# Another order of the same operations on all five engines of an attention and feed-forward kernel

**Profile.** The page is one execution under the profiler, slowest core; times in us unless marked ns, Lnnn a source line. Parts: engine busy times, 40 slices in busy tenths (PEclk is TensorE's granted clock), DMA queues, the critical chain, the costliest instruction groups (busy, mean ns, idle before and its releaser), DMA issues.

```text
span 1830.1 us, 65462 instructions
## 1 busy us (share of the span) xinstructions
PE 1629.2 (89%) x25744; PEld 1356.2 (74%) x25744; DVE 1312.3 (72%) x2750; ACT 1289.8 (70%) x2550; POOL 1242.6 (68%) x1213
## 2 busy tenths in 40 slices
PE   3898899899989989998999899899989998998995
PEld 3677777777777777777777777777777777777774
DVE  5587777677777777676777677777777777776761
ACT  2576777777677767776777677777777777776772
POOL 3387677776667866676877677777767776776751
PEclk9799999999999999999999999999999999999996
DMA  4112111112211111111111311111311111111111
GB/s 128 41 27 52 28 28 43 39 28 86 54 28 28 39 42 52 63 42 41 28 28 44 96 28 31 51 29 28 99 40 28 28 49 33 28 43 40 28 44 32
DMA packets 90059, 79.78 MB, mean 44 GB/s; under 512 B 65562, under 2 KB 76830, under 8 KB 88990
## 3 DMA queue, kind: packets, MB, share of 16 engines
q1 hardware_dynamic: 89758, 75.60, 15.2%
HBM read 17.91 MB, written 1.05 MB: 10 GB/s over the span
## 4 chain that ended last, share of the span: by engine, by line
PE 52%; SPq 20%; DMA 9%; ACT 9%; issue 8%; DVE 2%; POOL 0%; ACTq 0%; DVEq 0%; POOLq 0%
PE bank L1053 43%; DMA vb<-v 9%; PE bank L1162 5%; SPq L330 5%; SPq L329 4%; SPq L332 4%; SPq L331 3%; PE bank L1192 3%; ACT L682 2%; ACT pz L662 2%; SPq L358 2%; ACT v L612 2%; SPq L357 1%; ACT sq L601 1%; ACT gt L682 1%
## 5 line engine op out<-in xcount | busy, mean ns | idle before, releaser
L440 POOL TENSOR_TENSOR rot<-t 128x512 f32<-128x512 f32 x384 | 488.5, 1278 | 146.4 <-DVE t L879 146.3
L449 POOL TENSOR_TENSOR rot<-rot,rnorm 128x512 f32<-128x512 f32 x384 | 397.3, 1046 | 193.5 <-DVE rnorm L905 193.5
L1053 PE MATMUL bank<-w_hi,x_hi 128*128 128x512 f32 x576 | 273.5, 475 | 34.0 <-issue 28.9
L601 ACT ACTIVATE sq<-bank 128x512 f32<-128x512 f32 x384 | 229.4, 598 | 87.9 <-PE bank L1053 78.0
L888 DVE TENSOR_REDUCE n<-sq 128x8 f32<-128x512 f32 x384 | 256.5, 678 | 42.0 <-ACT sq L601 41.8
L875 DVE TENSOR_TENSOR t<-bank,rtab 128x512 f32<-128x512 f32 x384 | 260.8, 679 | 10.1 <-ACT sq L601 5.1
L879 DVE TENSOR_TENSOR t<-bank,rtab 128x512 f32<-128x512 f32 x384 | 261.4, 681 | 0.0
L662 ACT ACTIVATE pz<-bank 64x512 f32<-64x512 f32 x384 | 225.8, 588 | 42.6 <-PE bank L1192 37.9
L612 ACT ACTIVATE v<-bank 128x512 f32<-128x512 f32 x192 | 115.2, 600 | 188.1 <-DMA vb<-v 186.4
L1162 PE MATMUL bank<-ident,rot 128*128 128x128 f32 x1536 | 240.2, 279 | 2.5 <-ACT kt L625 1.4
L1053 PEld LDWEIGHTS bank<-kt,qt 64*32 64x32 f32 x12288 | 193.2, 112 | 60.1 <-issue 60.1
(11 more groups left out here) (88 smaller groups left out, 2853.6 us busy)
## 6 DMA issues: line engine op xcount, KB each, us to landing
vb<-v SPq DMA_DIRECT2D x96, 384.0 KB, 3.7
w_new<-in_Wqkv SPq DMA_DIRECT2D x6, 1536.0 KB, 7.9
vb<-v SPq DMA_DIRECT2D x48, 128.0 KB, 2.3
w_o<-in_Wo SPq DMA_DIRECT2D x6, 512.0 KB
xin<-x_tok SPq DMA_DIRECT2D x48, 64.0 KB, 2.1
xs<-x_tok SPq DMA_DIRECT2D x48, 64.0 KB, 2.0
xin<-x_tok SPq DMA_DIRECT2D x48, 56.0 KB, 3.0
xs<-x_tok SPq DMA_DIRECT2D x48, 56.0 KB, 2.0
```

The costliest lines, as they stand in the source:

```text
L440: g.tensor_tensor(rot[:, i * CH:(i + 1) * CH], t1[:, b:b + CH], t2[:, b:b + CH], ALU.add)\
L449: g.tensor_tensor(c, c, over(r, CHH, DH), ALU.mult).then_inc(s_sc[i], 1)
L601: a.activation(sq[:, (i % 2) * CH:(i % 2 + 1) * CH], pQ[QK_BANK[i]][:, :], ACT.Square)\
L1053: return t.matmul(o, l, r, start=start, stop=stop, skip_group_check=True)
```

**Timings so far.**

- time, median of 3 executions: 1829.64 us (1821.0 to 1832.6)
- profiled execution, its own time: 1831.91 us
- span of the profiled execution: 1830.1 us
- busy: PE, PEld, DVE, ACT, POOL: 89%, 74%, 72%, 70%, 68%
- mean granted clock of TensorE: 0.967
- chain that ended last, by engine: PE 52%, SPq 20%, DMA 9%, ACT 9%, issue 8%, DVE 2%
- chain, DMA by line: vb<-v 9%

**Task.**

```python
def local_attention(q, k, v):          # w = 32, nw = n // 32
    ...
    bk2, bv2 = (look(bk), look(bv))    # each window sees itself and the one before
    ...
    sim = jnp.einsum('bhwie,bhwje->bhwij', bq, bk2) * QK_SCALE
    sim = jnp.where(mask, -jnp.finfo(sim.dtype).max, sim)
    attn = jax.nn.softmax(sim, -1)
    out = jnp.einsum('bhwij,bhwje->bhwie', attn, bv2)
...
def attn_layer(x, Wqkv, qs, ksc, Wo):
    qkv = x @ Wqkv                     # 128 -> 3 * 1024
    q, k, v = jnp.split(qkv, 3, -1)
    ...
    q = l2norm(q) * qs
    k = l2norm(k) * ksc
    q = q * cos * scale + rotate_half(q) * sin * scale
    k = k * cos * inv + rotate_half(k) * sin * inv
    out = local_attention(q, k, v)
    return out @ Wo                    # 1024 -> 128
def ffn_layer(x, g, bln, W1, b1, W2, b2):
    ...
    xn = (x - mu) / jnp.sqrt(var + 1e-05) * g + bln
    hg = xn @ W1 + b1                  # 128 -> 2 * 341
    a, gate = jnp.split(hg, 2, -1)
    return a * jax.nn.gelu(gate, approximate=False) @ W2 + b2
for i in range(DEPTH):                 # DEPTH = 6
    x = attn_layer(shift_tokens(x), Wqkv[i], q_scale[i], k_scale[i], Wo[i]) + x
    x = ffn_layer(shift_tokens(x), ln_g[i], ln_b[i], W1[i], b1[i], W2[i], b2[i]) + x
```

**Change tried.** The same functions are called as often as before, in another order in the `iteration` of all five engines (POOL's new list is left out here, as are the removed lines of ACT, DVE and TensorE, which stand in the kernel above). Two lists of bank numbers change, and with them the `freed(...)` waits. In some lists a block's step number moves by one, so that block runs an iteration earlier or later against its neighbours.

```diff
@@ -52,7 +52,7 @@
 DEEP = 4
-QK_BANK, V_BANK = (1, 2, 1, 2, 0, 2, 0, 1), (2, 0, 0, 1)
+QK_BANK, V_BANK = (2, 0, 1, 2, 0, 2, 0, 2), (1, 0, 1, 1)
@@ -368,16 +368,16 @@
             sp.wait_ge(s_zero, 2)
 
             def iteration(n):
+                if live(n - 5):
+                    later_weights(n - 5)
+                if live(n - 3):
+                    copy_v1(n - 3)
+                if live(n - 1):
+                    load_x(n - 1)
+                if live(n - 3):
+                    copy_v0(n - 3)
                 if live(n - 4):
-                    later_weights(n - 4)
-                if live(n - 2):
-                    copy_v1(n - 2)
-                if live(n):
-                    load_x(n)
-                if live(n - 3):
-                    load_xs(n - 3)
-                if live(n - 2):
-                    copy_v0(n - 2)
+                    load_xs(n - 4)
 
             for n in range(STEPS + DEEP):
                 iteration(n)
@@ -688,91 +685,91 @@
 
             def iteration(n):
                 if live(n - 2):
...
+                    exps(n - 2, 3)
+                if live(n - 1):
+                    copy_v(n - 1, 0)
+                if live(n):
+                    take_x(n)
+                if live(n - 2):
+                    take_o(n - 2, 0)
+                if live(n - 1):
+                    copy_v(n - 1, 1)
                 if live(n - 4):
                     gelu(n - 4, 0)
...
+                if live(n):
+                    square(n, 0)
...
+                if live(n - 1):
+                    copy_v(n - 1, 3)
+                    next_hi(n - 1, 5)
+                if live(n):
+                    half_square(n, 0)
+                    square(n, 5)
+                    next_hi(n, 1)
+                if live(n - 1):
+                    take_p(n - 1, 0)
+                if live(n - 2):
+                    take_o(n - 2, 3)
+                if live(n - 1):
+                    copy_v(n - 1, 2)
+                    next_hi(n - 1, 4)
+                if live(n):
+                    square(n, 6)
+                    next_hi(n, 2)
+                    take_qk(n, 1)
+                if live(n - 1):
+                    exps(n - 1, 2)
+                if live(n):
+                    square(n, 7)
...
@@ -960,84 +957,79 @@
                 d.tensor_tensor(o, pF[:, 0:LEN], o, ALU.add).then_inc(s_xready, 1)
 
             def iteration(n):
...
                 if live(n - 2):
                     reciprocals(n - 2, 2)
+                    less_max(n - 2, 3)
+                if live(n):
+                    rest(n)
+                if live(n - 1):
+                    maxima(n - 1, 0)
+                if live(n - 2):
+                    sums(n - 2, 3)
+                    reciprocals(n - 2, 3)
                 if live(n - 4):
                     gated(n - 4, 0)
...
+                if live(n - 1):
+                    less_max(n - 1, 0)
+                if live(n):
+                    squares(n, 0)
+                    rotate(n, 0)
+                    squares(n, 1)
+                    rotate(n, 1)
+                    rotate(n, 2)
                 if live(n - 4):
                     gated(n - 4, 1)
...
+                if live(n):
+                    squares(n, 2)
                 if live(n - 3):
                     stats(n - 3)
+                if live(n):
+                    squares(n, 3)
+                if live(n - 1):
+                    maxima(n - 1, 1)
+                if live(n - 3):
                     moments(n - 3)
...
+                if live(n):
+                    rotate(n, 3)
...
@@ -1243,117 +1235,123 @@
                 last.then_inc(s_down, 1)
 
             def iteration(n):
...
+                if live(n - 1):
+                    freed((s_qte[7], 1, n - 2, 1), (s_xl, 1, n - 1, 1))
+                    turn_qk(n - 1, 1)
                 if live(n - 2):
                     freed((s_sub, 4, n - 2, 3))
                     scores(n - 2, 3)
...
+                if live(n - 4):
+                    freed((s_xready, 1, n - 5, 1))
+                    turn_normal(n - 4)
+                if live(n - 1):
+                    freed((s_qte[1], 1, n - 1, 1))
                     turn_qk(n - 1, 3)
                 if live(n - 3):
                     freed((s_ot, 4, n - 3, 4))
                     project_out(n - 3, 1)
+                if live(n - 1):
+                    freed((s_qte[3], 1, n - 1, 1))
+                    turn_qk(n - 1, 0)
+                if live(n - 2):
+                    freed((s_pte, 8, n - 2, 2))
+                    turn_p(n - 2, 1)
+                if live(n - 1):
+                    freed((s_rot, 8, n - 1, 7))
+                    project_v(n - 1, 1)
+                    freed((s_qte[0], 1, n - 1, 1))
+                    turn_qk(n - 1, 2)
+                if live(n - 2):
+                    freed((s_mid, TILES, n - 3, 2))
+                    values(n - 2, 0)
+                if live(n - 1):
+                    freed((s_qte[2], 1, n - 1, 1))
+                    turn_qk(n - 1, 4)
+                    freed((s_v[2], 1, n - 2, 1), (s_rot, 8, n - 1, 3))
+                    project_v(n - 1, 0)
+                if live(n - 4):
+                    freed((s_xg, 1, n - 4, 1))
+                    hidden(n - 4, 0)
+                if live(n):
+                    freed((s_qte[4], 1, n - 1, 1))
+                    take_in(n)
+                if live(n - 1):
+                    freed((s_sub, 4, n - 2, 4))
+                    scores(n - 1, 0)
+                if live(n - 2):
+                    freed((s_pte, 8, n - 2, 4))
+                    turn_p(n - 2, 2)
+                if live(n):
+                    freed((s_rot, 8, n - 1, 8))
+                    project(n, 0)
+                if live(n - 2):
+                    freed((s_ot, 4, n - 2, 1))
+                    values(n - 2, 1)
+                if live(n):
+                    freed((s_v[1], 1, n - 1, 1))
+                    project(n, 1)
+                if live(n - 1):
+                    freed((s_xl, 1, n, 1), (s_qte[4], 1, n - 1, 1))
+                    turn_qk(n - 1, 5)
+                if live(n):
+                    freed((s_v[0], 1, n - 1, 1))
+                    project(n, 2)
                 if live(n - 4):
                     freed((s_hm, HCH, n - 4, 1))
                     hidden(n - 4, 1)
                 if live(n - 1):
...
+                    freed((s_sub, 4, n - 1, 1))
+                    scores(n - 1, 1)
+                if live(n):
+                    freed((s_rot, 8, n, 1))
+                    project(n, 3)
+                if live(n - 1):
+                    freed((s_qte[5], 1, n - 1, 1))
+                    turn_qk(n - 1, 6)
                 if live(n - 2):
                     freed((s_ot, 4, n - 2, 2))
                     values(n - 2, 2)
                     freed((s_pte, 8, n - 2, 6))
                     turn_p(n - 2, 3)
...
+                if live(n - 4):
+                    freed((s_hm, HCH, n - 4, 2))
+                    hidden(n - 4, 2)
+                if live(n):
+                    freed((s_rot, 8, n, 2))
+                    project(n, 4)
+                if live(n - 1):
                     freed((s_qte[6], 1, n - 1, 1))
                     turn_qk(n - 1, 7)
...
+                if live(n - 2):
+                    freed((s_ot, 4, n - 2, 3))
+                    project_out(n - 2, 0)
+                if live(n - 4):
+                    freed((s_hm, HCH, n - 4, 3))
+                    down(n - 4)
+                if live(n - 1):
+                    freed((s_rot, 8, n, 3), (s_v[0], 1, n - 1, 1))
+                    project_v(n - 1, 3)
+                if live(n):
+                    freed((s_rot, 8, n, 4))
+                    project(n, 5)
+                if live(n - 1):
+                    freed((s_sub, 4, n - 1, 2))
+                    scores(n - 1, 2)
+                if live(n):
+                    freed((s_rot, 8, n, 5))
+                    project(n, 6)
+                if live(n - 1):
+                    freed((s_pte, 8, n - 2, 8))
+                    turn_p(n - 1, 0)
+                if live(n - 2):
+                    freed((s_mid, TILES, n - 2, 1))
+                    values(n - 2, 3)
+                if live(n - 1):
+                    freed((s_v[3], 1, n - 1, 1))
+                    project_v(n - 1, 2)
+                if live(n):
+                    freed((s_rot, 8, n, 6))
+                    project(n, 7)
 
             for n in range(STEPS + DEEP):
                 iteration(n)
```

More of the change, by code:

```diff
@@ L477, in iteration @@
             def iteration(n):
[L478 to L486, removed]
                 if live(n - 4):
                     deviation(n - 4)
+                if live(n - 1):
+                    add(n - 1, 3)
                 if live(n - 2):
-                    add(n - 2, 7)
-                    scale(n - 2, 5)
@@ L492, in iteration @@
[L492 to L499, removed]
```

(244 more changed lines are left out.)

31 lines of the change are left out of this document (removed).

**Outcome.** The kernel now needs 7.9% less time.

| | before | after |
|---|---|---|
| time, median | 1829.54 us (1821.0 to 1832.6) | 1682.91 us (1679.42 to 1690.31) |
| ratio after / before, 95% interval | | 0.9211 (0.9166 to 0.9255) |
| span of the profiled execution | 1830.1 us | 1679.6 us |
| TensorE busy, idle in that span | 1629.2, 200.9 us | 1604.1, 75.5 us |
| mean granted clock of TensorE | 0.967 | 0.991 |

The kernel is 147 us faster, 8% of its time. Of the 150.5 us between the two spans 125.4 are idle time of TensorE; the other 25.1 are its busy time, though it runs the same 25744 matmuls. The page after: its busy line, and the chain that ended last by engine.

What follows compares the result with a forecast made beforehand. TensorE was taken as busiest, 33.3 us work and 3.1 us idle per step, mostly waiting for vb. Removing 2.3 us and adding 0.7 us over 48 steps gains 77 us: 1830 - 77 = 1753 us, range 1705 to 1812.

Steps and rivals of the forecast that it cites:

- The cause: SyncE queue: ten transfers issued before the first-half copy of v, landing 11.9 us after ACT finishes v; moving load_xs saves 4.0 us.
- The wait of 2.3 us per step on TensorE would vanish: TensorE, second value product waiting for vb: 2.3 us per step over 48 steps, 112 us if all removed.
- New small waits of 0.7 us per step: All engines: reordering five queues was expected to add about 0.7 us of waits per step, reducing the gain to 77 us.
- the old wait of 0.7 us per step labelled "issue": TensorE: the part of its 3.1 us idle time per step put down to issue, 0.7 us.
- three engines are busy about 70% of the time: ACT, DVE and POOL: each 68 to 72% busy, given as a reason to expect new small waits.
- TensorE's work was taken to stay at 33.3 us per step: TensorE: the operations stay, so its busy time per step was claimed to remain 33.3 us.
- the forecast gain of 77 us: Whole kernel: 48 steps times 2.3 us of wait removed less 0.7 us of new waits.
- 15 us of work ahead of it against 9.1 us of path: TensorE's new order: 18 of 40 blocks, about 15 us, precede the value product needing vb; the copy's path needs 9.1 us.
- 6 us to spare: New lists, value product reading vb: slack between about 15 us of TensorE work and the 9.1 us path of the copy.
- the 11.9 us path: SyncE: from ACT finishing the last quarter of v at 926.20 to the first-half copy landing at 938.07.

**Why the prediction was wrong: right cause, size too small.**

Forecast was 1753 us with a range of 1705 to 1812; measured was 1682.91 us.

- **The cause** was put down to SyncE: it issued ten other transfers between ACT's last copy of the values `v` and the shifted copy of them, `vb`, four of them (`load_xs`, the shifted input of the feed-forward block) without need. That is the main cause. With these four moved behind the copy and nothing else changed, the kernel before took 1716 us instead of 1829; with them moved back in the kernel after, it took 1791 us instead of 1683. So 108 to 112 of the 147 us are this order.
- **The wait of 2.3 us per step on TensorE would vanish**: it did, from 113.0 us over the run to 0.4. The forecast put 112 us on it. That the swap alone gained 112 us too is partly luck: there TensorE waited 107 us less for `vb`, 24 less at the next projection and was busy 38 us less, and a new wait of 51 us, for DVE's last rotate, took part of it back.
- **New small waits of 0.7 us per step, 34 us in all, were subtracted**. This step failed. New waits came to only 0.3 us per step, and the old wait of 0.7 us per step labelled "issue", which the forecast kept, went with the main one. TensorE's whole idle time fell by 125.4 us, 12 more than the wait itself, and in the steady part it is busy 197 to 198 of 200 us. That three engines are busy about 70% of the time, on which the 0.7 us rested, says nothing of waits.
- **TensorE's work was taken to stay at 33.3 us per step**. This failed too. Its busy time fell by 25.1 us with the same matmuls, in the steady part from 33.2 to 32.3 us per step. In the trace before, the granted clock fell to 0.50, the lower of its two levels (1.2 of 2.4 GHz), behind 21 of the 47 waits for `vb`; behind one of them the first matmul of the next projection took 0.77 us where the mean is 0.48. After, it is 1.00 in the steady windows and 0.991 over the run. The Trainium skill (TensorE: Matmul & The Clock Gate, "HAM oscillation — how this bites in real kernels") describes a kernel whose matmuls start at the low clock after every DMA wait. The trace before agrees in kind, not for every wait. The clock does not explain the 25 us by itself: with the swap alone and TensorE's old list the busy time was 1591.0 us at a clock of 0.988, 38 us less than before, and with the new list it is 1604.1 us at 0.991. So about 13 us came back with the new lists; why was not looked into.
- **The sum**: the forecast gain of 77 us, the 34 us wrongly subtracted, the 12 us of idle time beyond the wait and the 25 us of busy time add up to 148 us.
- **The clock was no cost of its own, though.** With eight matmuls a step put into the wait, the clock of the kernel before rose from 0.967 to 0.989 and its time stayed (ratio 0.9996, 0.9979 to 1.0012). TensorE's own matmuls took about 41 us less, and TensorE stood idle for it instead, longest at the next projection. Busy time shortens the kernel after because TensorE has hardly any idle time left to absorb it; in the kernel before it did not.
- **The value product was taken for the one that needs the transfer in time**, with 15 us of work ahead of it against 9.1 us of path. For that route this held: with `load_xs` ahead of the copy again in the kernel after, TensorE's wait for `vb` was only 4.2 us over the run. It is not the only route, and this is what the prediction overlooked. ACT may overwrite `v` only when the transfer has read it, and the split of the next step's input (`take_x` on ACT, `x_lo` on DVE) and the next projection stand behind that copy. By the forecast the new lists had 6 us to spare; with the copy about 4 us later again they lost 108 us, and TensorE waited 75.5 us ahead of projections, labelled "issue". With a second buffer for `v` on top, which takes ACT's wait away, the loss shrank to 8 us (1691 us). In the kernel before, the same buffer alone gave 43 us (1787 us), so there both routes counted.
- **The other engines' orders** are worth 34 to 38 us. In the old lists DVE waited for `xs` ahead of the last rotate, so the next projection came late. With the four `load_xs` behind the copy and, on DVE, the statistics behind that rotate the kernel before took 1689 us, which can't be told from the kernel after. That shows one way to the whole gain; that the new lists gain theirs by the same wait was not tested.

What stays open: how the 43 us of the second buffer in the kernel before divide between ACT's route and the clock, since the buffer and the added matmuls were not run together; and why TensorE is busy 13 us longer in its new list.

**What to carry to other kernels.**

For a transfer that is late, list all who wait for it, also those that wait to overwrite what it reads, and follow what stands behind each in its engine's queue. Before reordering everything, move the urgent transfer ahead of the ones that nobody needs yet: here one swap in the queue of the issuing engine gave three quarters of the gain, and one swap on DVE the rest within the measurement. When a wait is repeated in every step and closes a loop, its removal is worth all of it until the next loop closes, which here took 51 us back; take the next loop from the trace of the cut kernel rather than from busy shares.

**What the runs showed of the hardware.**

Issuing took longer than moving. In the trace before, ten transfers took SyncE from 926.35 to 934.57 us, 0.55 to 1.55 us each, while the copy that then followed landed 3.38 us after its issue. The Trainium skill (DMA: Bandwidth & Descriptors, "Issuing engines are not separate DMA queues") says of the time that the issuing sequencer takes to initiate a DMA that it is "usually small relative to the DMA itself". For the copy alone the trace agrees, 0.55 of 3.38 us. But ten issues in a row were 8.2 us of the 11.9 us path, so with many transfers ahead in one queue this time is a term of its own.

In the kernel before the clock fell behind 21 of the 47 waits for `vb` and not behind the other 26. Their length does not tell them apart: TensorE had waited 1.96 to 3.88 us in the first kind and 1.00 to 3.24 us in the second. The clock was 0.50 at 903 to 905 us and at 940 to 942 us, but stayed up behind the wait that ended at 975 us. Windows of the kernel before there (columns as above):

```profile
973.00:975.00 2.00, 0.00 (x0) 0.00 (x0) 1.86 (x6) 0.00 (x0) 0.91 (x2) 1.00 0.66 197
975.00:977.00 2.00, 1.67 (x53) 1.41 (x57) 0.53 (x2) 1.69 (x4) 1.27 (x1) 1.00 0.00 0
977.00:979.00 2.00, 0.91 (x61) 0.77 (x49) 0.42 (x1) 1.99 (x6) 0.00 (x0) 1.00 0.03 8
```

Here the clock stayed up, and TensorE stood idle 1.1 of 2 us just before the projection (977 to 979 us), as it did 1.2 of 2 us in the kernel before with eight matmuls a step added inside the wait.
